# Token lists by products on TensorE, gated rows added by transfers, attention divided in its own stage, a search by two bits

## What was changed

- Attention: each unit of 512 queries is divided on VectorE in four pieces, one step of the schedule apart, and stored by one transfer in the plain layout. The router stage loads it and multiplies by the weights with no division of its own.
- The normed rows and the residual go to memory in the router stage, the residual straight to the output. Nothing is cleared in the front stage.
- The search finds two bits in a round: three candidates, each counted on the transposed gates by an operation with an accumulated sum, and one small product.
- The slots stage leaves, for each token and expert, a column, a tile and five marks (token number in two parts, gate in three bfloat16 parts). In the experts stage products of two indicator arrays with the marks give the list of tokens and gates of an expert; rows are gathered by it, five transfers an expert, and results, multiplied by the gate as they are copied out of PSUM, are added to the output by indirect transfers. The combining stage is gone.

```diff
                 def store(q, c):
                     u = q * NC + c
-                    cut = slice(c * BANK, (c + 1) * BANK)
-                    sp.wait_ge(o_copied, u + 1)
-                    for h in range(G):
-                        row = (q * G + h) * OUT
-                        sp.dma_start(o_dram[row:row + DH, cut], out[u % 2][h * DH:(h + 1) * DH, :]).then_inc(o_sent[u % 2], 16)
-                    sp.wait_ge(d_copied, u + 1)
-                    for h in range(G):
-                        row = (q * G + h) * OUT + DH
-                        sp.dma_start(o_dram[row:row + 1, cut], den[u % 2][h * DH:h * DH + 1, :]).then_inc(d_sent[u % 2], 16)
+                    sp.wait_ge(normed, 4 * (u + 1))
+                    sp.dma_start(o_dram[q * P:(q + 1) * P, c * BANK:(c + 1) * BANK], out[u % 2][:, :]).then_inc(o_sent[u % 2], 16)
...
+                PARTS, WIDE = 4, BANK // 4
+                def divide(u, r):
+                    if r > 0:
+                        part = slice((r - 1) * WIDE, r * WIDE)
+                        dve.wait_ge(inverted, u * PARTS + r)
+                        if r == 1:
+                            dve.wait_ge(o_copied, u + 1)
+                        dve.tensor_tensor(out[u % 2][:, part], out[u % 2][:, part], den[u % 2][:, part],
+                                          ALU.mult).then_inc(normed, 1)
+                    if r < PARTS:
+                        part = slice(r * WIDE, (r + 1) * WIDE)
+                        if r == 0:
+                            dve.wait_ge(d_copied, u + 1)
+                        dve.reciprocal(den[u % 2][:, part], den[u % 2][:, part]).then_inc(inverted, 1)
...
+                        n = q * NS + s - 4
+                        if n >= 0 and n % NS in END.values():
+                            turn += [(n // NS * NC + STEPS[n % NS][0], r) for r in range(PARTS + 1)]
...
+                        if turn:
+                            divide(*turn.pop(0))
...
-                sp.dma_start(share[:, :], ov[:, DH, :].rearrange("h (b q) -> h b q", b=P // H)).then_inc(den_in, 16)
-                ok = ov.rearrange("(k g) d n -> g d k n", k=KD)
-                for c in range(NC):
-                    for g in range(P // DH):
-                        sp.dma_start(oT[g * DH:(g + 1) * DH, :, c * BANK:(c + 1) * BANK],
-                                     ok[g, 0:DH, :, c * BANK:(c + 1) * BANK]).then_inc(o_in[c], 16)
...
+                ov = o_dram.rearrange("(k p) n -> p k n", p=P)
+                def load_o(c):
+                    cut = slice(c * BANK, (c + 1) * BANK)
+                    sp.dma_start(oT[:, :, cut], ov[:, :, cut]).then_inc(o_in[c], 16)
+                load_o(0)
                 sp.dma_start(W[:, :, :], w_o.rearrange("(k p) n -> p k n", p=P)).then_inc(w_in, 16)
-                sp.dma_start(grow[:, :], g2.partition_broadcast(P)).then_inc(w_in, 16)
-                sp.dma_start(Wr[:, :, :], w_router.rearrange("(k p) n -> p k n", p=P)).then_inc(w_in, 16)
+                for c in range(1, NC):
+                    load_o(c)
...
+                    sp.dma_start(out.rearrange("(t p) d -> p t d", p=P)[:, 4 * c:4 * c + 4, :],
                                  X1[:, 4 * c:4 * c + 4, :]).then_inc(res_out, 16)
+                for c in range(4):
+                    sp.wait_ge(z_ready, 4 * c + 4)
+                    sp.dma_start(z_dram.rearrange("(t p) d -> p t d", p=P)[:, 4 * c:4 * c + 4, :],
+                                 Z[:, 4 * c:4 * c + 4, :]).then_inc(z_out, 16)
...
-                for c in range(NC):
-                    if c >= 2:
-                        pool.wait_ge(o_ready, c - 1)
-                    for g in range(P // DH):
-                        pool.dma_start(by[c % 2][g * DH:(g + 1) * DH, :, :],
-                                       rv[g, :, c * BANK:(c + 1) * BANK].partition_broadcast(DH)).then_inc(by_in[c % 2], 16)
...
-                        part = oT[:, :, c * BANK:(c + 1) * BANK]
-                        dve.tensor_tensor(part, part, by[c % 2][:, :, :], ALU.mult).then_inc(o_ready, 1)
...
-                for c in range(TOP):
-                    pool.wait_ge(index_ready, c + 1)
-                    for t in range(T):
-                        pool.indirect_dma_start(out=xe_dram, out_offset=bass.IndirectOffsetOnAxis(ap=index[:, c, t:t + 1], axis=0),
-                                                in_=Z[:, t, :], in_offset=None, bounds_check=E * CAP - 1,
-                                                oob_is_err=False).then_inc(scattered, 16)
...
+                wide = lambda a: a[:, :, :].to_broadcast([P, T, E])
+                for c, value in enumerate((prob, left)):
+                    lk(dve.tensor_reduce(top[:, :, :], value[:, :, :], AX, ALU.max))
+                    lk(dve.tensor_tensor(best[:, :, :], value[:, :, :], wide(top), ALU.is_equal))
+                    lk(dve.tensor_tensor(weight[:, :, :], best[:, :, :], place_of[:, :, :], ALU.mult))
+                    lk(dve.tensor_reduce(top[:, :, :], weight[:, :, :], AX, ALU.max))
+                    lk(dve.tensor_tensor(chosen[c][:, :, :], weight[:, :, :], wide(top), ALU.is_equal))
+                    if c == 0:
+                        lk(dve.scalar_tensor_tensor(left[:, :, :], chosen[0][:, :, :], -2.0, prob[:, :, :], ALU.mult, ALU.add))
+                lk(dve.tensor_tensor(sel[:, :, :], chosen[0][:, :, :], chosen[1][:, :, :], ALU.add))
...
                 for n, bit in enumerate(BITS):
-                    lk(dve.tensor_scalar(cand[:, :], thr[:, :], 1 << bit, None, ALU.bitwise_or))
-                    dve.tensor_tensor(hit[:, :, :], G[:, :, :],
-                                      cand[:, None, :].bitcast(F32).to_broadcast([P, T, E]), ALU.is_ge).then_inc(hit_ready, 1)
-                    dve.wait_ge(counted, n + 1)
-                    lk(dve.tensor_reduce(room[:, :], ps_c[:, 0:T * E].rearrange("p (t e) -> p e t", e=E), AX, ALU.add))
-                    lk(dve.tensor_scalar(more[:, :], room[:, :], CAP - 0.5, None, ALU.is_gt))
-                    lk(dve.copy_predicated(thr[:, :], more[:, :], cand[:, :]))
-                line = thr[:, None, :].bitcast(F32).to_broadcast([P, T, E])
-                dve.tensor_tensor(over[:, :, :], G[:, :, :], line, ALU.is_gt)
-                dve.tensor_tensor(tie[:, :, :], G[:, :, :], line, ALU.is_equal)
-                lk(dve.tensor_tensor(hit[:, :, :], G[:, :, :], line, ALU.is_gt))
+                    for k in range(K):
+                        dve.tensor_scalar(passed[:, k, :], GT[:, :], cand[:, k:k + 1].bitcast(F32), None, ALU.is_ge, ALU.add,
+                                          accum_out=count[:, k:k + 1]).then_inc(passed_ready, 1)
+                    if n:
+                        lk(dve.scalar_tensor_tensor(thr[:, :], steps[:, :], BITS[n - 1], thr[:, :],
+                                                    ALU.logical_shift_left, ALU.bitwise_or))
+                    if n + 1 < len(BITS):
+                        lk(dve.scalar_tensor_tensor(base[:, :], number[:, :], BITS[n + 1], thr[:, :].to_broadcast([P, K]),
+                                                    ALU.logical_shift_left, ALU.bitwise_or))
+                    dve.wait_ge(added, n + 1)
+                    lk(dve.tensor_scalar(more[:, :], ps_c[:, 0:K], CAP - 0.5, None, ALU.is_gt))
+                    with nc.allow_low_precision(reason="a count of at most three"):
+                        lk(dve.tensor_reduce(steps[:, :], more[:, :], AX, ALU.add))
+                    if n + 1 < len(BITS):
+                        lk(dve.scalar_tensor_tensor(cand[:, :], steps[:, :].to_broadcast([P, K]), bit, base[:, :],
+                                                    ALU.logical_shift_left, ALU.bitwise_or))
+                lk(dve.scalar_tensor_tensor(thr[:, :], steps[:, :], BITS[-1], thr[:, :], ALU.logical_shift_left, ALU.bitwise_or))
...
+                lk(dve.tensor_copy(sloti[:, :, :], slot[:, :, :].rearrange("p t e -> p e t")))
+                lk(dve.tensor_scalar(parti[:, 0, :, :], sloti[:, :, :], P - 1, None, ALU.bitwise_and))
+                lk(dve.tensor_scalar(parti[:, 1, :, :], sloti[:, :, :], 7, None, ALU.logical_shift_right))
+                dve.tensor_copy(column[:, :, :], parti[:, 0, :, :])
+                dve.tensor_copy(tile[:, :, :], parti[:, 1, :, :])
+                lk(dve.tensor_tensor(rest[:, :, :], prob[:, :, :].rearrange("p t e -> p e t"),
+                                     over[:, :, :].rearrange("p t e -> p e t"), ALU.mult))
+                for n in range(2, 5):
+                    lk(dve.tensor_copy(marks[:, :, :, n], rest[:, :, :]))
+                    if n < 4:
+                        lk(dve.tensor_tensor(rest[:, :, :], rest[:, :, :], marks[:, :, :, n], ALU.subtract))
...
+                def gather(e):
+                    pool.wait_ge(list_ready, e + 1)
+                    if e:
+                        pool.wait_ge(x_full, e * ST)
+                    for s in range(ST):
```

(118 more changed lines are left out.)

220 lines of the change are left out of this document (88 added, 132 removed).

## The program it belongs to

```python
def _moe(x, w_router, w1, w2):
    xf = x.reshape(t, d)
    probs = jax.nn.softmax(xf @ w_router, axis=-1)
    g, eidx = jax.lax.top_k(probs, TOP_K)
    ...
    masked = jnp.where(fe[None, :] == jnp.arange(E)[:, None], fg[None, :], -jnp.inf)
    vals, idx = jax.lax.top_k(masked, CAP)
    valid = jnp.isfinite(vals)
    gates = jnp.where(valid, vals, 0.0)
    tok = tok_of[idx]
    xe = xf[tok]
    h = jax.nn.relu(jnp.einsum('ecd,edf->ecf', xe, w1))
    ye = jnp.einsum('ecf,efd->ecd', h, w2) * gates[..., None]
    y = jnp.zeros_like(xf).at[tok.reshape(-1)].add(ye.reshape(-1, d))
```

## Baseline

| | us |
|---|---|
| median of 3 runs | 2489.9 (2489.74 to 2499.09) |
| the profiled execution, its own time | 2498.5 |
| its span | 2496.5 |
| TensorE busy | 2117.8 (85%) |
| VectorE busy | 1490.0 (60%) |
| ScalarE busy | 1091.3 (44%) |
| GpSimd busy | 531.6 (21%) |
| TensorE idle ahead of the output projection's products, from 1650 us on | 48.1, of it 38.9 put down to a load and 9.2 to the multiplied attention output |
| from one result's copy to the next, last expert (2429.02 to 2434.46) | 5.4 |
| weight load of 128x128 bfloat16 for a counting product, mean | 0.105 |

### Profiler output for the unedited kernel

One profiled execution on the slowest core, in us unless ns is written; L12 is line 12 of the kernel. 1 busy time (PEld: TensorE's weight loads), 2 busy tenths in 40 slices (PEclk: granted clock), 3 DMA queues, 4 the chain that ended last, 5 costly groups with the idle time before them and its releaser, 6 DMA issues. The chain is left out here.

```text
span 2496.5 us, 42717 instructions
## 1 busy us (share of the span) xinstructions
PE 2117.8 (85%) x18144; PEld 1242.3 (50%) x18144; DVE 1490.0 (60%) x2300; ACT 1091.3 (44%) x1070; POOL 531.6 (21%) x445
## 2 busy tenths in 40 slices
PE   6799999999978999799999999965830699999990
PEld 3444444444433444344444444422620688888880
DVE  7768888888856667476666666503352343434323
ACT  5678888888852323134444444440200332222210
POOL 0000000000002114334555555553205000000005
PEclk9899999999988999589999999987755799999995
DMA  6312112112113117530300400025103433333307
GB/s 253 135 43 71 44 64 71 48 60 71 51 58 149 44 66 304 117 85 18 85 19 18 102 18 22 6 51 136 51 0 134 177 114 110 114 110 114 110 26 273
DMA packets 91917, 221.30 MB, mean 89 GB/s; under 512 B 10320, under 2 KB 19664, under 8 KB 84912
## 3 DMA queue, kind: packets, MB, share of 16 engines
q1 hardware_dynamic: 80640, 176.50, 22.0%
q0 software_dynamic: 11088, 42.08, 4.7%
HBM read 154.72 MB, written 59.51 MB: 86 GB/s over the span
## 5 line engine op out<-in xcount | busy, mean ns | idle before, releaser
L449 ACT ACTIVATE m_step<-m_ub,gat_bias 128x2048 bf16<-128x2048 f32 x256 | 493.9, 1992 | 119.4 <-DVE m_mask L526 109.0
L1144 DVE TENSOR_REDUCE t_rm<-t_m 128x1 f32<-128x512 f32 (+3 forms) x640 | 375.8, 609 | 208.7 <-PE t_m L1193 129.2
L1104 ACT ACTIVATE t_E<-t_s 128x1024 f32<-128x1024 f32 (+3 forms) x320 | 277.6, 894 | 376.8 <-PE t_s L1213 187.3
L526 DVE TENSOR_TENSOR m_mask<-m_step,gat_adjT 128x2048 bf16<-128x2048 bf16 x256 | 306.7, 1222 | 82.3 <-ACT m_step L449 72.1
L1083 POOL TENSOR_TENSOR t_total<-t_E 128x1024 f32<-128x1024 f32 (+2 forms) x160 | 307.7, 1935 | 174.5 <-PE t_d L1237 174.5
L1193 PE MATMUL t_m<-t_K,t_Q 96*128 96x512 f32 (+3 forms) x640 | 276.5, 454 | 36.8 <-DVE t_rm L1144 16.8
L1193 PEld LDWEIGHTS t_m<-t_K,t_Q 96*128 96x128 f32 x640 | 126.4, 202 | 192.2 <-DVE t_rm L1144 125.0
L566 PE MATMUL m_bd<-m_mask,m_S 128*32 128x512 bf16 x3072 | 211.3, 379 | 8.0 <-DVE m_mask L526 7.8
L566 PE MATMUL m_bd<-gat_adjT,m_S 128*32 128x512 bf16 x3072 | 211.3, 379 | 4.8 <-PE m_dn L566 4.8
L566 PE MATMUL m_bd<-m_mask,m_neg 128*32 128x512 bf16 x3072 | 211.2, 379 | 0.0
L1210 PE MATMUL t_s<-t_Q,t_K 97*128 97x512 f32 (+3 forms) x640 | 209.8, 404 | 0.5 <-ACT t_E L1104 0.5
(11 more groups left out here) (270 smaller groups left out, 3280.1 us busy)
## 6 DMA issues: line engine op xcount, KB each, us to landing
a_adj<-in_adj SPq DMA_DIRECT2D x16, 1024.0 KB, 5.1
m_ub<-scratch_uac SPq DMA_DIRECT2D x16, 1024.0 KB, 4.8
e_w1r<-in_L_ffn_w SPq DMA_DIRECT2D x8, 2048.0 KB, 8.3
e_w2r<-in_L_ffn_w SPq DMA_DIRECT2D x8, 2048.0 KB, 8.8
t_Q<-scratch_parts SPq DMA_DIRECT2D x48, 256.0 KB, 4.7
scratch_xe<-o_zeros POOLq DMA_DIRECT2D x10, 1024.0 KB, 4.9
e_xe<-scratch_xe SPq DMA_DIRECT2D x8, 1280.0 KB, 9.0
scratch_ye<-e_ye POOLq DMA_DIRECT2D x40, 256.0 KB, 2.3
```

The lines of the kernel that those rows point to most:

```text
L449: act.activation(step[n % RELUS][:, :], ub[h % 2][:, :], ACT.Relu, bias=bias[:, j, h:h + 1], scale=BIG).then_inc(step_ready, 1)
L526: dve.tensor_tensor(mask[n % MASKS][:, :], step[n % RELUS][:, :], adjT[:, j, :], ALU.min).then_inc(mask_ready, 1)
L1104: act.activation(E[n % 3][:, two, off:BANK], ps_s[:, two, off:BANK], ACT.Exp, scale=SCALE).then_inc(exp_done[z], 1)
L1144: dve.tensor_reduce(rm[:, h, t, ch:ch + 1], ps_m[i % 2][:, 0:w], AX, ALU.max).then_inc(entry_read, 1)
```

## A guess before measuring

TensorE was taken to bound attention and the experts, with transfers, VectorE's search and GpSimd's scatter between. Terms 12 - 28 - 18 - 41 + 2 + 10 - 52 gave -115 us from 2489.9, written as 2376 us, range 2346 to 2408.

## Timing with the edit

The kernel now needs 4.9% less time.

The changed kernel takes 2370.1 us (median of 4 runs, 2367.9 to 2375.3), the kernel before 2493.3 us beside it (median of 4 runs; the three of the table before are among them). The ratio is 0.951 with a 95% interval of 0.948 to 0.953: about 123 us faster. The profiled executions have spans of 2366.2 and 2496.5 us, 130.3 us apart.

What follows compares the result with a forecast made beforehand.

Steps and rivals of the forecast that it cites:

- the later lists: In the experts, six later lists of 16 short products each, 0.105 us per product, about 1.7 us a list: plus 10 us.
- the output product: Projection after attention: one division, one store and two 1 MB loads save about 19 us, stalls on scaled columns 9.2: minus 28.
- attention: Attention stage: VectorE's 16 divisions in four pieces take some 70 us; with TensorE's two buffers, charged as plus 12 us.
- The end: After the last result's copy: the combining stage goes, one gated row block is added by a transfer, some 10 us: minus 52.
- The scatters: From the search's end to the last scatter, 49 us: scatters go, a few short VectorE operations stay: minus 41 us.
- the first list: Before the first expert product: waiting for marks, a list and five gathers in place of one load: plus 2 us.
- Search: Threshold search: thirty rounds of 1.61 us become fifteen of about 1.9 us, with the turns added: minus 18 us.
- What could have made it slower: Experts: an adding transfer over 15 us longer than 10.9 us between buffer uses, with attention held: about 2520 us; slower 0.03.

## Looking back

### Why the prediction was right, and where it missed

The time forecast, 2376 us, is 6 us above the 2370.1 us measured, and the sum of -115 us stands against -123 us of the medians and -130 us of the spans (2489.9 less 115 is 2374.9, and not the 2376 written there). The main cause of the shorter time is the one it named: serial steps in which TensorE had nothing to do were taken out. TensorE's busy time shows it, 2117.8 us before and 2115.8 after. Three quarters came from the lists with their gathers and adding transfers: with these alone, and the old division and search, the kernel took 2398.9 us where the kernel before took 2491.5 beside it. Two terms of the sum were mis-sized, the later lists by 8 us and the output product by 6, and both made the forecast too high; the other terms are right to 3 us, though one of them, attention, in part by luck.

- **The end, -52 us.** Measured -50.7. With the combining stage put back alone the last result's copy was followed by 64.6 us in place of 11.3, and the kernel took 2425.6 us in place of 2370.1.
- **The scatters, -41 us.** From the thresholds to the experts' first load it was 55.0 us and is 11.1, -44.0. 32 scatters, one every 1.28 us on GpSimd, stood between the index and the next stage, and their landing and the change of stage behind them. Now the rows are stored in order in the router stage, beside its own products, and some 10 us of VectorE work are left. The forecast counted up to the last scatter and not to the first load, so this term and the one of the first list are best judged together: from the thresholds to the first expert product it was 76.2 us and is 34.4, -41.9 for a forecast of -39. No run had the scatters put back alone; this term rests on the traces.
- **Output product, -28 us (19 and 9): mis-sized.** Measured -34.2: -21.9 for the way to the first product and -12.3 for what follows it. The forecast named the quotient's way through memory and sixteen narrow loads as what the old product waited for. That way was not the last to end. Its last step, the multiplication of the first columns on VectorE, was over at 1702.2 us, and the product started at 1707.9:

```profile
1699.88 2.29 DVE L1393 TENSOR_TENSOR r_oT<-r_oT,r_by 128x2048 f32<-128x2048 f32 x1 [22.58 <-DMA r_by<-scratch_rec]
```

For the last 5.7 us it waited for weights that stood behind the sixteen loads in one queue: the output weights, issued at 1681.4 and landed 24.8 us later, and at the end the small router weights, which the product no longer waits for. The DMA engines had a busy share of 0.92 in that whole gap, so what filled it was transfers. In what follows, the stalls of 9.2 us went as forecast, and the products themselves, busy for 60.6 us before, take 57.7, which the forecast left out: their mean granted clock was 0.93 with the stalls between them and is now 0.96.
- **Search, -18 us.** Measured -19.7 with the turn of the thresholds. A round of two bits takes 1.83 us where a round of one took 1.61. With the old search put back alone the kernel took 2384.7 us.
- **Attention, +12 us.** Measured +12.1, and for the reason given. VectorE has much idle time there, yet the pieces of division come between reductions, and TensorE, with two buffers to fill, waits for these longer: 29.2 us in place of 16.8, and 17.1 with the division left out. VectorE is busy for 73 us more (466.9 against 394.3), of it 60 for 64 reciprocals of 0.94 us, and TensorE's idle time grows by 13. That the stage's length came out at just 12 has some luck in it: the 12 us were a charge and not a sum, and the mean granted clock of the stage was 0.94 in the kernel before, 0.95 in the changed one and 0.96 in another execution of the old attention code, which took 646.3 us and not 656.8. Against that one the changed attention is 22.6 us longer. With the old division put back alone the kernel took 2384.9 us, so the exchange pays: the way through memory behind attention cost more.
- **First list and gathers, +2 us.** From the first load to the first expert product it takes 2.1 us more, on landmarks that are not the forecast's, as said above.
- **The term that missed most: the six later lists, +10 us.** The stretch with them in it grew by 2.3 us in all. The forecast priced each of the 16 products of a list by the mean of a weight load, 0.105 us. That is the time from start to end of one instruction; loads and products overlap. In the stretch of the experts the 16 pairs took 1924.98 to 1925.40, 0.42 us, or 0.026 us a pair, as this timeline of TensorE in the changed kernel shows:

```profile
1924.75 0.39 PE L1850 MATMUL e_y<-e_w2l,e_hTh 128*128 128x512 f32 x1
1924.98 0.56 PE L1804 MATMUL e_h<-e_moved,e_spot 128*128 128x25 bf16 x16
1925.40 0.63 PE L1813 MATMUL e_t<-all_ident,e_xe 128*128 128x128 f32 x4
```

Six lists of 0.42 us make 2.5 us.

The Trainium skill, "TensorE: Matmul & The Clock Gate", section "Back-to-back issue gap", gives about 60 cycles (25 ns at 2.4 GHz) from one product to the next for up to 64 columns. It gives that for products by themselves and says that their formula counts too little for short products that each have a weight load. In this trace each product has its own load and the spacing is 26 ns all the same, so here the measurement decides.

- **What could have made it slower**, by the forecast, was an adding transfer that holds its buffer more than 15 us too long. It takes 5.6 us from issue to landing (median of 40) and its buffer is used again after 10.9 us; the stretch of the experts was 478.9 us with adding transfers and 479.4 with plain stores. GpSimd's own instruction takes 1.6 us (median of 40; the mean on the profile's page is 2.0). The Trainium skill, "Perfetto Trace Analysis", section "DMA Instruction — SWDGE (GPSIMD)", says that this end is that of making descriptors and not of the movement; the trace agrees, with 1.6 us against 5.6 to the landing.

### What to carry to other kernels

Where stages are in series, look for the stretch in which the bounding engine is at zero, and ask which of its work needs only data that were there earlier: rows stored in order and gathered by a list replaced rows scattered to places, and results added as they come replaced a stage at the end. Price each such stretch from landmark to landmark: here a sum of seven such terms missed by 8 us of 123 by the medians, and the division, the search and the combining stage, put back one at a time, cost within 8 us of what their stretches of the trace gave. Where a stretch ends in a wait for several loads, look up when each of them landed. Price short pipelined products by the distance of starts in a stream, not by the mean of one, and count an off-path engine's extra work by what it delays, not by how idle it is.

### What the runs showed of the hardware that was not expected

The same attention code doesn't take the same time in each execution. It took 656.8 us in the kernel before and 656.4 us in the changed kernel with the old division put back, but 646.3 us in the kernel that has the old division and the old search and only the lists of the change, where VectorE's work and TensorE's waits for it are the same (17.1 us against 16.8 and 16.9). The windows of one stretch of the kernel before (length, busy time of PE, PEld, DVE, ACT and POOL, clock, DMA share, GB/s):

```profile
1290.00:1300.00 10.00, 9.69 (x59) 4.38 (x61) 6.54 (x11) 5.41 (x6) 4.86 (x3) 1.00 0.00 0
1300.00:1310.00 10.00, 8.70 (x54) 3.65 (x50) 5.28 (x10) 3.60 (x4) 4.60 (x3) 0.90 0.01 2
1310.00:1320.00 10.00, 10.00 (x76) 5.45 (x68) 4.62 (x11) 3.07 (x6) 6.40 (x8) 0.93 0.30 73
```

The same place in the kernel that has only the lists of the change:

```profile
1286.00:1296.00 10.00, 9.69 (x62) 4.36 (x61) 6.52 (x11) 5.38 (x6) 4.90 (x3) 1.00 0.00 0
1296.00:1306.00 10.00, 8.70 (x61) 3.72 (x53) 5.28 (x10) 3.60 (x4) 5.47 (x4) 1.00 0.01 2
1306.00:1316.00 10.00, 9.80 (x82) 6.16 (x81) 6.32 (x14) 3.90 (x6) 5.49 (x7) 1.00 0.31 80
```

In the first the granted clock has a mean of 0.90 and 0.93 for 20 us, so some 3.4 us of them were at 1.2 GHz (an estimate from the two means) and the rest at 2.4, although TensorE was busy for 9.69 of the 10 us before and for 8.70 of those in which it fell; in the second, after the same 9.69 and with the same 8.70, it stays at 2.4 GHz. The distance between two copies of denominators there is 47.4 us in the first and 45.7 in the second. Over the whole of attention the mean clock was 0.94 in the one and 0.96 in the other, and TensorE was busy for 622.2 and 611.1 us with the same 3728 products: several such dips make up the 10 us. The runs of the kernel before lie between 2484.4 and 2502.6 us; that such dips make this width is likely and not shown. What decides whether one comes was not tried. A difference of a few us between two kernels of this length is therefore read from landmarks within a stage and from TensorE's idle time there, not from spans.
